# Graph attention with a layer norm: fewer warming products, an earlier left score row, moved gate products, a merged tail

### Which function is being tuned?

```python
type_sum_a = adj @ x;  type_sum_b = adj @ x
attn_a = sigmoid(concat([type_sum_a, x], axis=1) @ Wa.T + ba)
attn_b = sigmoid(concat([type_sum_b, x], axis=1) @ Wb.T + bb)
h = x @ W_sa
s_left = h @ a_sa[0, :256];  s_right = h @ a_sa[0, 256:]
scores = s_left[:, None] + s_right[None, :]
e = where(adj != 0, exp(-leaky_relu(scores, 0.01)), 0.0)
attn = e / (sum(e, axis=1, keepdims=True) + 1e-05)
x_a = attn @ h
x_b = adj @ (x @ W_gcnb) + b_gcnb
y = x + sigmoid(attn_a * x_a + attn_b * x_b)
out = (y - mean(y)) / sqrt(var(y) + 1e-5)        # along the last axis
```

### What does the change do?

WARM_UP goes from 20 to 8. On TensorE the left scores of the first group are spread ahead of the first two transposes, and ScalarE makes their row of exponentials first, and copies the second pair of adj only when the first is scaled. The gate products, one block in each of the steps 6 to 21, stand at steps 9, 11, 13, 14, 15, 19 to 23, 27, 28, 28, 29, 29 and 30. In the tail the statistics of the first block stand ahead of the fourth mix_block, two blocks share each addition of the epsilon and each power on GpSimd, the first two blocks share the operation that makes their shift, and GpSimd does its three additions before any power.

```diff
--- before.py
+++ after.py
@@ -28,7 +28,7 @@
 ROWS = 512
 RAW_SLOTS = 5
 AHEAD = 2
-WARM_UP = 20
+WARM_UP = 8
 A_SLOTS = 6
 AQ_SLOTS = 4
 E_PAIRS = 3
@@ -206,6 +206,9 @@
 
             return (q // BLOCKS + 1) * CPAIRS + PROJECT_AT[q % BLOCKS]
 
+
+        GATE_DOTS_AT = (9, 11, 13, 14, 15, 19, 20, 21, 22, 23, 27, 28, 28, 29, 29, 30)
+
         def proj_a_bank(c, b):
             return post_bank[0] if c < LAST else (tp_bank[0], tp_bank[1], acc[A0], acc[A1])[b]
 
@@ -406,9 +409,9 @@
             for _ in range(WARM_UP):
                 nc.tensor.transpose(post_bank[1][:, 0:P], ident_f[:, :], ident_f[:, :])
             spread_vecs()
+            spread_s_left(0)
             transpose_adj(0)
             transpose_adj(1)
-            spread_s_left(0)
             sum_adj_pair(0)
             for k in range(PAIRS - 1):
                 sum_adj_pair(k + 1)
@@ -534,7 +537,7 @@
                 nc.scalar.activation(mix_buf(q), mix_buf(q), ACT.Sigmoid).then_inc(sig_ready, 1)
 
             def normalise(q):
-                act.wait_ge(shift_ready, q + 1)
+                act.wait_ge(shift_ready, q + 1 if q < LAST * BLOCKS else LAST * BLOCKS + 1 + (q - LAST * BLOCKS) // 2)
                 if 2 <= q < LAST * BLOCKS:
                     act.wait_ge(out_stored[q % 2], 16 * (q // 2))
                 nc.scalar.activation(out_buf(q), y_buf(q), ACT.Identity, bias=shift[:, q, :],
@@ -542,11 +545,11 @@
 
             high_x(0, 2)
             high_x(2, 2)
+            row_of_w(0)
             copy_adj(0)
-            copy_adj(1)
-            row_of_w(0)
             exps(0)
             scale_adj(0)
+            copy_adj(1)
             scale_adj(1)
             for k in range(PAIRS):
                 c, at = k // CPAIRS, k % CPAIRS
@@ -732,16 +735,28 @@
                                                scalar=alpha[:, q, :], in1=mix_buf(q), op0=ALU.mult,
                                                op1=ALU.add).then_inc(mix_ready, 1)
 
-            def statistics(q):
+            def block_stats(q):
                 if q < T - 1:
                     dve.wait_ge(y_ready, q + 1)
                 else:
                     dve.wait_ge(last_y_ready, 1)
                 nc.vector.bn_stats(stats[:, q, :], y_buf(q)).then_inc(stats_ready, 1)
+
+            def moments(q):
                 dve.wait_ge(stats_ready, q + 1)
                 nc.vector.bn_aggr(mean_var[:, q, :], stats[:, q, :]).then_inc(mean_var_ready, 1)
+
+            def statistics(q):
+                block_stats(q)
+                moments(q)
                 dve.wait_ge(mean_var_ready, q + 1)
                 nc.vector.tensor_scalar(var_eps[:, q, :], mean_var[:, q, 1:2], LN_EPS, None,
+                                        ALU.add).then_inc(var_eps_ready, 1)
+
+            def add_eps_of_two(i):
+                two = slice(LAST * BLOCKS + 2 * i, LAST * BLOCKS + 2 * i + 2)
+                dve.wait_ge(mean_var_ready, LAST * BLOCKS + 2 * i + 2)
+                nc.vector.tensor_scalar(var_eps[:, two, :], mean_var[:, two, 1:2], LN_EPS, None,
                                         ALU.add).then_inc(var_eps_ready, 1)
 
             def shift_of(q):
@@ -778,8 +793,9 @@
                 done = blocks_at(k - AHEAD - 2)
                 if done is not None:
                     statistics(done[0] * BLOCKS + done[1])
-                if CPAIRS - 2 <= k < CPAIRS - 2 + T:
-                    gate_dots(k - CPAIRS + 2)
+                for q in range(T):
+                    if k == GATE_DOTS_AT[q]:
+                        gate_dots(q)
                 if k:
                     low_e(k)
                 if k == 6:
@@ -811,18 +827,28 @@
                 gate_sums(LAST, b)
             for b in range(2, BLOCKS):
                 scale_attn(LAST * BLOCKS + b)
-            for b in range(BLOCKS):
+            for b in range(BLOCKS - 1):
                 mix_block(LAST, b)
-            statistics(LAST * BLOCKS)
-            statistics(LAST * BLOCKS + 1)
-            shift_of(LAST * BLOCKS)
+            block_stats(LAST * BLOCKS)
+            mix_block(LAST, BLOCKS - 1)
+            moments(LAST * BLOCKS)
+            block_stats(LAST * BLOCKS + 1)
+            moments(LAST * BLOCKS + 1)
+            add_eps_of_two(0)
             dve.wait_ge(sig_ready, T)
             nc.vector.tensor_tensor(y_buf(T - 1), x_sb[:, T - 1, :], mix_buf(T - 1), ALU.add).then_inc(last_y_ready, 1)
-            shift_of(LAST * BLOCKS + 1)
-            statistics(LAST * BLOCKS + 2)
-            statistics(LAST * BLOCKS + 3)
-            shift_of(LAST * BLOCKS + 2)
-            dve.wait_ge(rstd_ready, T)
+            block_stats(T - 2)
+            moments(T - 2)
+            dve.wait_ge(rstd_ready, LAST * BLOCKS + 1)
+            two = slice(LAST * BLOCKS, LAST * BLOCKS + 2)
+            nc.vector.scalar_tensor_tensor(out=shift[:, two, :], in0=mean_var[:, two, 0:1], scalar=-1.0,
+                                           in1=rstd[:, two, :], op0=ALU.mult, op1=ALU.mult).then_inc(shift_ready, 1)
+            block_stats(T - 1)
+            moments(T - 1)
+            add_eps_of_two(1)
+            dve.wait_ge(rstd_ready, LAST * BLOCKS + 2)
+            nc.vector.scalar_tensor_tensor(out=shift[:, T - 2, :], in0=mean_var[:, T - 2, 0:1], scalar=-1.0,
+                                           in1=rstd[:, T - 2, :], op0=ALU.mult, op1=ALU.mult).then_inc(shift_ready, 1)
             nc.vector.tensor_scalar(out_buf(T - 1), y_buf(T - 1), mean_var[:, T - 1, 0:1], rstd[:, T - 1, :],
                                     ALU.subtract, ALU.mult).then_inc(last_out_ready, 1)
 
@@ -883,12 +909,13 @@
             residual(LAST * BLOCKS - 1)
             deviation(LAST * BLOCKS - 2)
             deviation(LAST * BLOCKS - 1)
-            residual(LAST * BLOCKS)
-            for q in range(LAST * BLOCKS + 1, T - 1):
+            for q in range(LAST * BLOCKS, T - 1):
                 residual(q)
-                deviation(q - 1)
-            deviation(T - 2)
-            deviation(T - 1)
+            for i in range(2):
+                pool.wait_ge(var_eps_ready, LAST * BLOCKS + i + 1)
+                two = slice(LAST * BLOCKS + 2 * i, LAST * BLOCKS + 2 * i + 2)
+                nc.gpsimd.tensor_tensor(rstd[:, two, 0], var_eps[:, two, 0], minus_half[:, :].to_broadcast([P, 2]),
+                                        ALU.pow).then_inc(rstd_ready, 1)
 
 
 _INS = ["x", "adj", "L0_gnn_W_sa", "L0_gnn_a_sa", "L0_gnn_W_gcnb", "L0_gnn_b_gcnb",
```

### Where does the old version spend its time?

How to read it: one execution, slowest core, us unless ns; L and a number is a source line. 1 busy time by engine, 2 the same in 40 slices (tenths; PEclk the granted TensorE clock), 3 DMA queues, 4 the chain that set the end, 5 groups by cost and what they waited for, 6 DMA issues and landing times.

```text
span 219.7 us, 3525 instructions
## 1 busy us (share of the span) xinstructions
PE 202.4 (92%) x1178; PEld 165.5 (75%) x1178; DVE 159.9 (73%) x399; ACT 146.2 (67%) x262; POOL 52.6 (24%) x79
## 2 busy tenths in 40 slices
PE   6699799999999999999999899999999999999940
PEld 3577588777878888887887688887896788888830
DVE  2559999888797776877867787757766575758573
ACT  2397769687866858578843859578944858573642
POOL 3511111111003323232112323222121322222052
PEclk9999999999999999999999999999999999999995
DMA  5999999999705979594607969744019265543002
GB/s 170 349 307 390 338 272 292 313 298 261 219 23 202 294 142 288 95 282 88 194 24 251 258 128 265 144 101 81 0 59 263 50 119 115 101 101 84 24 0 96
DMA packets 19827, 38.89 MB, mean 177 GB/s; under 512 B 2017, under 2 KB 8033, under 8 KB 19810
## 3 DMA queue, kind: packets, MB, share of 16 engines
q0 software_dynamic: 4608, 16.78, 35.1%
q1 hardware_dynamic: 15202, 21.90, 29.4%
HBM read 19.80 MB, written 2.10 MB: 100 GB/s over the span
## 4 chain that ended last, share of the span: by engine, by line
PE 52%; DVE 21%; issue 10%; ACT 10%; DMA 4%; POOL 2%; SPq 1%; POOLq 0%; DVEq 0%; ACTq 0%
PE acc L349 15%; PE acc L365 15%; PE acc L373 7%; PE post_bank L393 7%; DVE e_t L639 6%; PE tp_bank L334 4%; ACT a_t L476 4%; DMA raw<-in_adj_dram 4%; DVE e_lo L647 3%; DVE early L622 3%; DVE t_lo L664 2%; ACT aq_t L484 2%; DVE den_parts L653 2%; ACT e_hi L491 2%; POOL rstd L858 1%
## 5 line engine op out<-in xcount | busy, mean ns | idle before, releaser
L349 PE MATMUL acc<-a_t,x_parts 128*128 128x512 f32 x256 | 64.4, 394 | 3.3 <-ACT a_t L476 3.2
L365 PE MATMUL acc<-e_hi,x_parts 128*128 128x512 f32 x256 | 66.6, 402 | 0.7 <-ACT e_hi L491 0.7
L639 DVE SCALAR_TENSOR_TENSOR e_t<-w_row,p_col,aq_t 128x512 f32<-128x512 f32 x64 | 45.1, 748 | 22.4 <-ACT aq_t L484 20.7
L349 PEld LDWEIGHTS acc<-a_t,x_parts 128*128 128x128 f32 x256 | 46.6, 188 | 13.9 <-ACT a_t L476 2.4
L365 PEld LDWEIGHTS acc<-e_hi,x_parts 128*128 128x128 f32 x256 | 45.8, 188 | 9.1 <-ACT e_hi L491 0.8
L491 ACT ACTIVATE e_hi<-e_t 128x1024 fp32r<-128x1024 f32 x32 | 34.0, 1061 | 22.2 <-DVE e_t L639 21.6
L647 DVE TENSOR_TENSOR e_lo<-e_t,e_hi 128x1024 fp32r<-128x1024 f32 x32 | 39.1, 1222 | 9.4 <-ACT e_hi L491 9.4
L484 ACT ACTIVATE aq_t<-tp_bank,q_col 128x512 f32<-128x512 bf16 x64 | 40.6, 699 | 0.1
L476 ACT ACTIVATE a_t<-tp_bank 128x512 fp32r<-128x512 bf16 x64 | 34.6, 595 | 7.2 <-PE tp_bank L334 6.9
L373 PE MATMUL acc<-e_lo,x_parts 128*128 128x512 f32 x128 | 34.5, 391 | 0.0
L866 POOL DMA_DIRECT2D den_parts<-e_t x24 | 20.9, 871 | 36.1 <-DVE e_t L639 24.9
(11 more groups left out here) (88 smaller groups left out, 179.0 us busy)
## 6 DMA issues: line engine op xcount, KB each, us to landing
den_parts<-e_t POOLq DMA_DIRECT2D x32, 512.0 KB, 4.9
raw<-in_adj_dram SPq DMA_DIRECT2D x15, 1024.0 KB, 11.2
x_sb<-in_x_dram SPq DMA_DIRECT2D x4, 512.0 KB, 9.4
out_dram<-y_out SPq DMA_DIRECT2D x12, 128.0 KB, 1.7
raw<-in_adj_dram SPq DMA_DIRECT2D x2, 512.0 KB, 7.7
out_dram<-raw SPq DMA_DIRECT2D x4, 128.0 KB, 1.7
w_raw<-in_L_gnn_W_sa_dram SPq DMA_DIRECT2D x1, 256.0 KB, 2.9
w_raw<-in_L_gnn_W_gcnb_dram SPq DMA_DIRECT2D x1, 256.0 KB, 10.7
```

The source lines that it names most:

```text
L349: mm = nc.tensor.matmul(acc[A0 + h][:, :], x_parts[:, part, t, h * P:(h + 1) * P], a_t[:, u % A_SLOTS, :], start=(t == 0 and part == HI), ...
L365: nc.tensor.matmul(acc[E0 + h][:, :], x_parts[:, part, t, h * P:(h + 1) * P], e_hi[:, k % E_PAIRS, i, :], start=(t == 0 and part == HI), s ...
L639: nc.vector.scalar_tensor_tensor(out=e_t[:, k % E_PAIRS, i, :], in0=w_row[:, c, :], scalar=p_col[:, u % T:u % T + 1], in1=aq_t[:, u % AQ_S ...
```

### What were the times without the change?

| what | before |
|---|---|
| median of 3 runs | 221.34 us (220.91 to 221.42) |
| the profiled execution: its time, its span | 221.48 us, 219.7 us |
| TensorE, VectorE, ScalarE, GpSimd busy | 92%, 73%, 67%, 24% |
| adj and x loads, den_parts DMAs: DMA engines' busy share, 17 to 45 us | 1.02 to 1.06 |
| VectorE busy from 17 to 30 us, 30 to 45 us, 45 to 59 us | 12.90 of 13 us, 13.07 of 15 us, 11.66 of 14 us |
| TensorE busy in the same | 11.36, 14.88, 14.00 us |
| TensorE waits for ScalarE's a_t | 3 times, 3.2 us, the longest 1.6 us |
| TensorE waits for den_sum | once, 0.30 us |
| TensorE's instructions in each microsecond from 4 to 8 us | 5, 7, 7, 11 |
| the last of the vectors is written | 5.81 us |
| VectorE's last mix_block starts; its last output row starts | 211.16 us; 216.79 us |

### What happened to the run time?

The kernel now needs 0.55% less time.

The changed kernel took 220.0 us (median of four runs, 219.72 to 220.18), the kernel before 221.2 us beside it (220.91 to 221.42). The ratio is 0.9945 with a 95% interval of 0.9927 to 0.9963, so 0.8 to 1.6 us less, and 1.2 us by the ratio.

The account below looks back on a forecast made before the run. VectorE sets the pace from about 17 to 30 us, then TensorE except at handovers, until the tail's small operations. 0.9 + 0.3 + 0.7 + 0.9 = 2.8 us off 221.34 us gave 218.5 us, range 217.2 to 220.6 us.

Parts of the forecast that it names:

- the start: Kernel start: dot products some 1.5 us earlier, first high part of e at 14.7 instead of 15.63 us, giving 0.9 us.
- the second handover: Second change of adjacency chunk: moving gate products away shortens 17.23 us to the third's 16.54 us, giving 0.69 us.
- the tail: Kernel end: VectorE free 1.7 us earlier, last stores' end from 217.68 to about 216.8 us, giving 0.9 us.
- strongest rival: At the start, TensorE's first two pairs may run at half speed, 4 us more, ending about 222.5 us; slower: chance 0.05.
- The first handover: First change of adjacency chunk: TensorE's wait of 0.30 us for the sum of the denominators falls away.
- In the steps that get two of them VectorE has room: Steps given gate products of two blocks: VectorE can take them; no loss was counted in the sum.

### Why was the prediction wrong?

The prediction was 218.5 us, 2.8 us less in four terms: 0.9 us at the start, 0.3 us and 0.7 us at the first and the second handover (where TensorE goes from one chunk of adjacency rows to the next), 0.9 us in the tail. Measured were 220.0 us and 1.2 us less. The direction, the range, and the terms of the second handover and the tail held; the size did not.

**The main cause of the measured gain is the tail.** With the changed tail alone the kernel took 220.21 us against 221.3 us, 0.8 us less by the ratio of the runs, and in every trace with this tail (the changed kernel, the tail alone and two more) the way from the fourth mixing product to the end of the last store issue was 5.56 to 5.58 us instead of 6.52 us. The prediction put this term at 0.9 us, and at the right place: VectorE's chain won more (from the fourth mixing product to its last row it is 4.01 us instead of 5.63 us), but the stores follow ScalarE's last row: from its end to the end of the last issue it is 0.83 us in both kernels (216.85 to 217.68 us before, 215.38 to 216.21 us after).

**The step that failed is the start, forecast at 0.9 us.** The prediction shifted the dot products forward by 1.5 us (measured 1.39 us), gave its forecast no cost for slower TensorE products, and put the first high part of e at 14.7 us. It came at 15.55 us, 0.08 us earlier than before. With only eight warming products, and TensorE idle for 2.0 us while it waits for the left scores, its products ran at half pace on both sides of the gap: 1.09 us instead of 0.60 us for the four products that spread the vectors, 1.11 us instead of 0.60 us for the four that spread the left scores, which now stand ahead of the transposes, and 1.91 us for sixteen transposes that had taken twice 0.62 us. ScalarE's first copy came 0.92 us later than before. With twelve warming products put in that gap, and nothing else changed, the last two took 0.65 and 1.09 us, the first high part of e came at 14.88 us, and the kernel took 219.19 us. With the start alone the kernel took 221.42 us against 221.22 us before, no difference. So what failed the step is what the prediction had named as its strongest rival, less work ahead of the gap and the first pairs at half speed; it was given as a way to end at 222.5 us, and it cost some 0.7 us, most of what the start would have won. The remaining 0.2 us, 14.88 against 14.7 us, was not traced. That half pace cost no more fits with VectorE setting the pace from 17 to 30 us (12.90 of 13 us busy): in the changed kernel with its gate products one block to a step TensorE's first sixteen sums took 5.41 us where they had taken 3.92 us before, and yet its transposes near 38.7 us came no later than in the changed kernel itself (38.70 and 38.94 us). The number of warming products does not decide the pace alone: with only the gate products moved, and all twenty kept, the four products that spread the vectors took 1.06 us and the first eight transposes 0.99 us in the trace.

What shows the pace here is the duration of equal products, for the granted clock of the windows from 5 to 12 us reads 1.00, the 2.4 GHz level, in both kernels (two windows of the changed kernel, then the second one in the kernel before; busy time and instructions of TensorE, its weight loads, VectorE, ScalarE and GpSimd, then the granted clock, DMA share and GB/s):

```profile
5.00:9.00 4.00, 1.99 (x11) 1.41 (x9) 2.76 (x16) 1.15 (x2) 2.77 (x4) 1.00 0.84 241
9.00:12.00 3.00, 3.00 (x21) 2.73 (x22) 1.46 (x9) 1.60 (x4) 0.00 (x0) 1.00 1.07 386
...
9.00:12.00 3.00, 1.73 (x21) 1.55 (x22) 2.56 (x16) 1.53 (x3) 0.21 (x1) 1.00 1.05 385
```

The second row says 3.00 us busy for 21 products; before, in the third row, 21 products were 1.73 us. TensorE had been busy 3.37 us of the four before that window in the kernel before, and 1.99 us here. The Trainium skill, page "TensorE: Matmul & The Clock Gate", section "Part 1: The HAM clock gate", states that "the default state is throttled, and activity releases the throttle", with 1.2 and 2.4 GHz as the two levels; the durations in the traces agree with two such levels, with 1.11 against 0.60 us for the same four products. The same page's section "Seeing it yourself" warns that the recorded clock events have been unreliable, and the row with 1.00 over products of half pace agrees with that too.

**The second handover, forecast at 0.69 us, gave 0.70 us.** From TensorE's transposes ahead of it to the third transposes behind those it was 19.34 us before and is 18.64 us now, the same in all four kernels with the gate products moved away from it. The prediction had read off the third handover, which had no gate products before either, what the second would become, and that was sound.

**The first handover, forecast at 0.3 us, gave nothing.** The prediction took TensorE's wait of 0.30 us for the sum of the denominators as removed, but it stayed at 0.3 us: step 9 keeps the gate products of one block, and it is in that step that VectorE joins the denominators; what went from steps 6 to 8 only left VectorE idle (its busy time from 45 to 59 us fell from 11.66 to 9.55 us) while TensorE's transposes kept their times. With the gate products taken out of step 9 the handover shrank from 8.10 to 7.58 us and the wait went.

**"In the steps that get two of them VectorE has room" did not hold, and the late gate products cost 0.31 us.** From TensorE's transposes in step 28 to the first projection of the tail it is 16.28 or 16.29 us in the five kernels without gate products of two blocks in a step, and 16.59 to 16.63 us in the three with them; put back to one block in a step, and none behind step 27, it is 16.28 us again. Whether two blocks to a step or the late steps did it was not taken apart. In the last steps the order inside the step counts: the gate products stand ahead of e_lo and of the sum that the gates wait for (z). In the changed kernel this sum started at 190.32 us, in that of before at 190.35 us, so VectorE had nothing left there of TensorE's lead of 0.81 us; ScalarE's copies and the next products of e wait behind it, and 0.50 us was left at the first projection of the tail. The chain that ended last runs through VectorE there, where it ran through TensorE before (the changed kernel by time from 182 us; start, us, what):

```profile
188.42 0.41 DVE gate_products L694
188.85 0.34 DVE gate_products L694
189.19 0.14 DVE e_lo L650
...
190.40 0.08 DVE z L720
190.50 0.21 ACT attn L528
...
198.69 1.21 DVE t_lo L667 x2
...
200.03 0.96 PE tp_bank L396 x6
```

Part of this chain is a gate product that took more than twice its time. It started while GpSimd was adding x to a block (timeline of the changed kernel):

```profile
183.30 0.42 DVE L694 CUSTOM_DVE_ANT_0 gate_products<-x_sb,gate_rows 128x256 f32<-128x256 f32 x1
...
183.40 0.92 POOL L880 TENSOR_TENSOR y<-x_sb,mix 128x256 f32<-128x256 f32 x1 [4.82 <-ACT mix L537]
...
183.64 0.96 DVE L694 CUSTOM_DVE_ANT_0 gate_products<-x_sb,gate_rows 128x256 f32<-128x256 f32 x1
```

Before, no gate product stood in this step. The 0.54 us more are larger than the 0.31 us lost, so this meeting of the two engines may be much of the loss; no run took it apart from the number and the place of the gate products.

With the terms as measured, 0.96 for the tail, 0.70 for the second handover and 0.1 for the start, less 0.31 for the late gate products, the sum is 1.45 us, near the 1.47 us by which the last store moved in the profiled executions, and within the 0.8 to 1.6 us of the timed ones. The tail, the gate products and the start, each alone, gave 0.8, 0.2 and -0.1 us, together 0.9 us, within that interval as well. Taken off the forecast of 2.8 us, the start's missing 0.8, the first handover's 0.3 and the 0.31 given back leave 1.4 us.

### What carries over to other kernels?

Durations of TensorE read from a trace of before need not hold when the work ahead of them is changed: before warming work is cut or moved ahead of a wait, ask what keeps the engine busy in the new gap; here the same products put in the gap gave 0.7 us. A small operation moved off one wait has to be followed to its new step with the order inside the step, not with the step's busy time; and if the next step of the same kind already lacks it, that step's length is a good forecast. Look also at what GpSimd does at that moment. In a tail that ends in a queue of stores, as this one, look for the last engine that hands over a row: it set the gain, not the one whose chain got shortest.

### What did the runs show of the hardware?

- TensorE's granted clock read 1.00 while equal products took 1.11 and 0.60 us in two kernels; in this case the durations, and not that column, told the pace.
- Half pace came with eight warming products and nothing in the gap in all four such kernels; with twenty ahead of the vectors it came in one of three, for the twelve products behind them.
- Even an unchanged start varied between executions: twenty warming products took 3.81 us in one and 4.53 us in two others, and the first high part of e came at 15.63, 15.07 and 15.46 us.
- The wait of VectorE for the last accumulating transfer was 0.27 to 0.51 us in three kernels and absent in five, and with it the way from the tail's first projection to the fourth mixing product was 0.3 to 0.6 us longer. What makes the transfer land later in some was not tried.
- A gate product (VectorE, two inputs of 128x256) that started while GpSimd ran one of its additions of x took 0.95 to 0.97 us, in all 51 cases in the eight traces, five of them in the kernel before and eight in the changed one; the other 205 took 0.41 or 0.42 us. The addition took longer too, 0.92 us near 183.4 us in the changed kernel, where it was 0.73 us near 183.3 us before, with no gate product beside it. So a gate product moved beside a GpSimd addition took 0.54 us more than its own time.
